# First score panel's opening rows loaded ahead of the role branch, a finer first tile, another order of panels, and a later start of the odd cores' loads

**Profiler page.** How to read it: one execution, slowest core, us unless ns; L and a number is a source line. 1 busy time by engine, 2 the same in 40 slices (tenths; PEclk the granted TensorE clock), 3 DMA queues, 4 the chain that set the end, 5 groups by cost and what they waited for, 6 DMA issues and landing times.

```text
span 878.6 us, 15119 instructions; the slowest of 8 cores (858.5 to 878.6 us)
## 1 busy us (share of the span) xinstructions
PE 842.3 (96%) x5521; PEld 454.6 (52%) x5585; DVE 363.4 (41%) x862; ACT 343.9 (39%) x747; POOL 149.1 (17%) x195
## 2 busy tenths in 40 slices
PE   3999999999999999999999999999999999999993
PEld 1444555555555555555555554444445666655551
DVE  1121254545555545464545555464553000022244
ACT  0211255654656455555555654101222222223334
POOL 6000012221222112122121222001112000001223
PEclk9999999999999999999999999999999999999997
DMA  8999802240522235222450117937903900006224
GB/s 149 172 169 171 147 1 49 50 94 3 97 49 49 45 54 97 49 43 38 114 97 1 36 69 166 285 118 112 176 0 60 215 15 1 1 1 144 97 97 195
DMA packets 13616, 77.45 MB, mean 88 GB/s; under 512 B 1632, under 2 KB 1632, under 8 KB 6624
## 3 DMA queue, kind: packets, MB, share of 16 engines
q0 software_dynamic: 9504, 57.51, 36.4%
q1 hardware_dynamic: 4032, 18.90, 5.5%
HBM read 124.47 MB, written 9.44 MB: 152 GB/s over the span
## 4 chain that ended last, share of the span: by engine, by line
PE 90%; DMA 5%; issue 2%; POOL 1%; DVE 1%; ACT 1%; POOLq 0%; DVEq 0%; ACTq 0%
PE p L247 64%; PE no L247 18%; DMA ws_a<-wsp 5%; PE tb L247 4%; PE aw L247 3%; PE st L247 1%; POOL xfm_a L301 1%; POOL ws_a L301 0%; ACT sqd_a L294 0%; DVE x_a L1172 0%; ACT mv_a L291 0%; POOLq L1388 0%; ACT x_a L291 0%; DVE bst_a L1008 0%; DVE x_a L267 0%
## 5 line engine op out<-in xcount | busy, mean ns | idle before, releaser
L247 PE MATMUL p<-s_a,xfm_a 128*128 128x512 bf16 x1117 | 253.0, 379 | 1.8
L247 PEld LDWEIGHTS p<-s_a,xfm_a 128*128 128x128 bf16 x1152 | 111.2, 98 | 123.9
L555 POOL TENSOR_TENSOR ng_a<-ng_a,gt_a 128x512 f32<-128x512 f32 x36 | 45.7, 1271 | 300.1 <-ACT gt_a L291 244.7
L247 PE MATMUL p<-x2fm_a,s_a 128*128 128x384 bf16 x512 | 87.5, 326 | 0.0
L267 DVE TENSOR_TENSOR awm_a<-aw,cbs 128x1024 bf16<-128x1024 f32 (+1 forms) x38 | 44.4, 1168 | 99.7 <-PE aw L247 99.7
L247 PE MATMUL p<-s_a,ofm_a 128*128 128x512 bf16 x325 | 74.6, 379 | 0.6
L247 PE MATMUL p<-xfm_a,wq_a 128*128 128x384 bf16 x384 | 66.2, 326 | 0.0
L247 PEld LDWEIGHTS p<-x2fm_a,s_a 128*128 128x128 bf16 x512 | 48.4, 97 | 32.1 <-issue 0.6
L247 PE MATMUL p<-xfm_a,wk_a 128*128 128x384 bf16 x384 | 64.4, 326 | 0.0
L247 PE MATMUL no<-s_a,ofm_a 128*128 128x512 bf16 x235 | 54.1, 379 | 0.3
L247 PEld LDWEIGHTS p<-s_a,ofm_a 128*128 128x128 bf16 x336 | 32.1, 98 | 36.1
(11 more groups left out here) (150 smaller groups left out, 1090.1 us busy)
## 6 DMA issues: line engine op xcount, KB each, us to landing
s_a<-w1p POOLq DMA_DIRECT2D x10, 1024.0 KB, 14.5
x_a<-x_main SPq DMA_DIRECT2D x9, 1024.0 KB, 13.0
s_a<-wvp POOLq DMA_DIRECT2D x8, 1024.0 KB, 18.6
s_a<-wgp POOLq DMA_DIRECT2D x8, 1024.0 KB, 12.0
s_a<-wop POOLq DMA_DIRECT2D x8, 1024.0 KB, 13.1
y<-x_a SPq DMA_DIRECT2D x16, 512.0 KB, 2.8
xfm_a<-xt_main POOLq DMA_DIRECT2D x12, 384.0 KB, 23.1
ws_a<-wsp POOLq DMA_DIRECT2D x8, 512.0 KB, 27.3
```

The source lines that it names most:

```text
L247: return t.matmul(out, lhsT, rhs, start=start, stop=stop, is_transpose=tp, skip_group_check=skip)
L555: g_tok[it] = gop(lambda e: e.tensor_tensor(b, b, gt.ap(0, 512), ALU.mult), [sg, n])
```

**Starting point.**

| what | us |
|---|---|
| time, median of 3 runs (lowest, highest) | 878.39 (877.83, 879.69) |
| the profiled execution's own time | 880.18 |
| its span on the slowest core (core 4, role a) | 878.6 |
| spans of the even cores 0, 2, 4, 6 | 877.6, 876.9, 878.6, 878.0 |
| spans of the odd cores 1, 3, 5, 7 | 858.5, 860.5, 859.1, 860.8 |
| PE busy on core 4 | 842.3 (96%) |

**Computes.**

```python
# per sequence (4 of them, 2048 tokens, D = 2048), 16 heads
q, k, v = x @ Wq, x @ Wk, x @ Wv                 # head widths 64, 64, 128
s = clip(x @ Ws, -32, 32)                        # 16 heads x 64 slots = 1024 columns
o = chunk_abc(q, k, v, s)                        # gated slot attention, running over tokens
o = o * rsqrt(mean(o * o) + EPS) * g_norm_weight * silu(x @ Wg)
x = layernorm(x + o @ Wo)
h = relu(x @ W1 + b1); alpha = softmax(h @ W2 + b2)
x = layernorm(x + sum_k alpha_k * (U_k (V_k x))) # 8 experts of rank 64
```

**Change tried.**

- The first 4 contraction steps of Ws panel 0 (512 KB) get a buffer of their own, `ws_first`, and GpSimd issues their load before its role branch. The load of the constants `cfs` on SyncE goes before the branch too.
- The first x tile, and panel 0 with it, comes in pieces of 4, 4, 4, 2, 1 and 1 contraction steps; the second tile in 2, 2, 4, 4, 4.
- Panel 1 is loaded after the second x tile and before the third. TensorE takes tiles 0 and 1 with panel 0, then both with panel 1 (six banks), then tile 2 with panel 0 and with panel 1.
- An odd core runs 60 products on a constant, not 30, before its other loads go out.
- In role a the load of Wg, which waits for panel 0 to be used up, now waits for the later point at which tile 2 has used it.

```diff
+    def given(self, sem):
+        self.n[sem] += 16
+        return (sem, self.n[sem])
...
-    def quarter(self, i, q):
+    def rows(self, i, k0, nk):
         b, w = self.tiles[i]
-        c0, n = b * KC + q * (KC // 4) * w, KC // 4 * w
+        c0, n = b * KC + k0 * w, nk * w
         return self.tile.ap(c0, n), self.dram[:, c0:c0 + n]
...
+    QUARTERS = [(0, 4), (4, 4), (8, 4), (12, 4)]
+    PIECES = [[(0, 4), (4, 4), (8, 4), (12, 2), (14, 1), (15, 1)], [(0, 2), (2, 2), (4, 4), (8, 4), (12, 4)]]
+    def pieces(i):
+        return PIECES[i] if i < 2 else QUARTERS
     def load_x(i):
         fm, n = parts[i]
-        for q in range(4):
-            out, src = fm.quarter(n, q)
+        for q, (k0, nk) in enumerate(pieces(i)):
+            out, src = fm.rows(n, k0, nk)
             xq_tok[(i, q)] = gdma(out, src, f"X{i}{q}")
-            if i == 0:
-                kt0.append(gdma(ws[0].ap(q * QW, QW), sh.wsp[0:128, q * QW:(q + 1) * QW], f"W{q}"))
-
-    t_cf = ydma(cfs.ap(0, 40), sh.cfd, "CF")
+            if i == 0 and q:
+                kt0[k0] = gdma(ws[0].ap(k0 * 512, nk * 512), sh.wsp[0:128, k0 * 512:(k0 + nk) * 512], f"W{q}")
+
+    t_cf = P.given("CF")
...
-        for i in range(30):
-            t_go = mm(ST[:, :], vr[0].ap(0, 128), vr[0].ap(0, 512), True, True, [z], inc=(i == 29))
+        for i in range(60):
+            t_go = mm(ST[:, :], vr[0].ap(0, 128), vr[0].ap(0, 512), True, True, [z], inc=(i == 59))
         P.wait("gpsimd", [t_go])
-    kt0 = []
+    kt0 = {0: P.given("W0")}
     QW = KC // 4 * 512
-    for i in range(3):
+    for i in range(2):
         load_x(i)
     kt1 = [gdma(ws[1].ap(q * QW, QW), sh.wsp[128:256, q * QW:(q + 1) * QW], f"WS{q}") for q in range(4)]
     t_cb = gdma(cbs.ap(0, 1408), sh.cbd, "CB")
-    for i in range(3, len(parts)):
+    for i in range(2, len(parts)):
         load_x(i)
...
+    def ws_ap(panel, k):
+        return ws_first.ap(k * 512, 512) if panel == 0 and k < 4 else ws[panel].ap(k * 512, 512)
+    def s_part(ch, panel, bank, q):
         i, fm, c = ch
-        for k in range(4 * quarter, 4 * quarter + 4):
-            tok = mm(bank[:, :], fm.ap(k, c * 128, 128), ws[panel].ap(k * 512, 512), k == 0, k == KC - 1,
-                     ([xq_tok[(i, quarter)], kt_ws[panel](k)] if k % 4 == 0 else []) + (fr(bank) if k == 0 else []),
-                     inc=(k == KC - 1))
+        k0, nk = pieces(i)[q]
+        for k in range(k0, k0 + nk):
+            w = [xq_tok[(i, q)]] if k == k0 else []
+            if panel == 0:
+                w.append(kt0.get(k))
+            elif k % 4 == 0:
+                w.append(kt1[k // 4])
+            tok = mm(bank[:, :], fm.ap(k, c * 128, 128), ws_ap(panel, k), k == 0, k == KC - 1,
+                     w + (fr(bank) if k == 0 else []), inc=(k == KC - 1))
         return tok
...
-    sets = [[P0, P1, NP], [OB, *AW]]
-    for i, panel in ((0, 0), (1, 0), (2, 0), (0, 1)):
-        banks = sets[(i + panel) % 2]
-        for q in range(4):
-            for n in range(3):
-                ch = seq[3 * i + n]
-                m = s_part(ch, panel, banks[n], q)
-                if q == 3:
-                    s_evict(ch, panel, banks[n], m)
-        if (i, panel) == (2, 0):
-            s0_done = m
+    six = [P0, P1, NP, OB, *AW]
+    def s_quarter(ch, panel, bank, q4):
+        for q, (k0, nk) in enumerate(pieces(ch[0])):
+            if k0 // 4 == q4:
+                m = s_part(ch, panel, bank, q)
+        return m
+    for i in range(2):
+        for q in range(len(pieces(i))):
+            for n in range(3 * i, 3 * i + 3):
+                m = s_part(seq[n], 0, six[n], q)
+                if q == len(pieces(i)) - 1:
+                    s_evict(seq[n], 0, six[n], m)
+    for q4 in range(4):
+        for n in range(6):
+            m = s_quarter(seq[n], 1, six[n], q4)
+            if q4 == 3:
+                s_evict(seq[n], 1, six[n], m)
     set_free(AW2, *fr(AW[0]), *fr(AW[1]))
     rot[0] = 0
+    for ch in seq[6:9]:
+        s_unit(ch, 0)
+    s0_done = sp_done[0]
...
-    for ch in seq[3:9]:
+    for ch in seq[6:9]:
         s_unit(ch, 1)
...
+        sh.ws_first = Tile(nc.alloc_sbuf_tensor_at("wsf", [128, 2048], BF16, offset=sh.base + 168 * 1024), 2048)
...
             @block.sync
             def _(eng):
+                eng.dma_start(out=sh.cfs.ap(0, 40), in_=sh.cfd).then_inc(sh.sems["CF"], 16)
                 run(eng, "sync")
             @block.gpsimd
             def _(eng):
+                eng.dma_start(out=sh.ws_first.ap(0, 2048), in_=sh.wsp[0:128, 0:2048]).then_inc(sh.sems["W0"], 16)
                 run(eng, "gpsimd")
```

More of the change, by code:

```diff
@@ L160, in tile @@
         return Tile(h, cols)
+    ws_first = sh.ws_first
     ws = [tile(f"ws{i}", KC * 512, BF16, at["ws"][i] * K1) for i in range(2)]
@@ L394, in emit @@
     sp_done = [None]
-    kt_ws = [lambda k: kt0[k // 4], lambda k: kt1[k // 4]]
-    def s_part(ch, panel, bank, quarter):
+    def ws_ap(panel, k):
+        return ws_first.ap(k * 512, 512) if panel == 0 and k < 4 else ws[panel].ap(k * 512, 512)
+    def s_part(ch, panel, bank, q):
         i, fm, c = ch
-        for k in range(4 * quarter, 4 * quarter + 4):
-            tok = mm(bank[:, :], fm.ap(k, c * 128, 128), ws[panel].ap(k * 512, 512), k == 0, k == KC - 1,
-                     ([xq_tok[(i, quarter)], kt_ws[panel](k)] if k % 4 == 0 else []) + (fr(bank) if k == 0 else []),
-                     inc=(k == KC - 1))
+        k0, nk = pieces(i)[q]
[7 more added lines that the diff above has]
+                     w + (fr(bank) if k == 0 else []), inc=(k == KC - 1))
         return tok
@@ L416, in s_unit @@
         bank = next_bank(gen)
-        for q in range(4):
+        for q in range(len(pieces(ch[0]))):
             m = s_part(ch, panel, bank, q)
         s_evict(ch, panel, bank, m)
-    sets = [[P0, P1, NP], [OB, *AW]]
-    for i, panel in ((0, 0), (1, 0), (2, 0), (0, 1)):
-        banks = sets[(i + panel) % 2]
-        for q in range(4):
-            for n in range(3):
-                ch = seq[3 * i + n]
-                m = s_part(ch, panel, banks[n], q)
-                if q == 3:
-                    s_evict(ch, panel, banks[n], m)
-        if (i, panel) == (2, 0):
-            s0_done = m
+    six = [P0, P1, NP, OB, *AW]
[15 more added lines that the diff above has]
+                s_evict(seq[n], 1, six[n], m)
     set_free(AW2, *fr(AW[0]), *fr(AW[1]))
     rot[0] = 0
+    for ch in seq[6:9]:
+        s_unit(ch, 0)
+    s0_done = sp_done[0]
     kt_k, kt_q, kt_v, kt_g = [None] * NG, [None] * NG, [None] * NG, [None] * NG
@@ L466, in emit @@
     t_ep = e_tok[(seq[8], 1)]
-    t_x = [xq_tok[(i, q)] for i, (fm, n) in enumerate(parts) if fm is xfm for q in range(4)]
+    t_x = [xq_tok[(i, q)] for i, (fm, n) in enumerate(parts) if fm is xfm for q in range(len(pieces(i)))]
     if not NPF:
@@ L1367, in build_program @@
         names = (["MM", "VE", "SC", "GP", "CB", "CF", "XP", "UT", "WS0", "WS1", "WS2", "WS3"]
-                 + [f"W{i}" for i in range(4)]
-                 + [f"X{i}" for i in range(9)] + [f"X{i}{q}" for i in range(5) for q in range(4)]
+                 + [f"W{i}" for i in range(6)]
+                 + [f"X{i}" for i in range(9)] + [f"X{i}{q}" for i in range(5) for q in range(6)]
                  + [f"R{i}{j}" for i in range(5) for j in range(2)] + ["OD0", "OD1"])
```

**Effect.** Change in run time: -0.37%.

The kernel after took 875.94 us (median), the kernel before 879.16 us in the same comparison: a ratio of 0.9963, 95% interval [0.9952, 0.9973], about 3.2 us. Two of the eight executions of the kernel after fell in a slower state with a lower granted clock (955.0 and 1011.2 us); they count in its median and not in the ratio, and the median of the other six is 875.69 us. The profiled execution after took 876.09 us, with even cores at 873.5 to 874.5 us and odd cores at 862.6 to 865.1 us.

A forecast was written before the change was run, and what follows sets the result against it. The prediction took the even cores to set the end, their TensorE waiting only for Ws loads (16.7 us on core 4). Gains 1.0 + 1.9 + 1.5 - 0.3 + 0.2 = 4.3 us gave 874.1 us, range 872.0 to 876.3.

The forecast's parts named there:

- The even cores set the end, and what the opening gives back reaches it: Whole kernel: odd cores finish some 18 us earlier, so time saved in the even cores' opening should reach the end.
- Practically never idle: TensorE on core 4 after the score stage: practically no idling, its 16.7 us of load waits all falling in that stage.
- First term: Opening loads: moving 512 KB ahead of the branch brings the first tile's end forward by about 1 us.
- Second term: First tile's end: a last piece of one contraction step leaves 3 of 12 products; 9, or 1.9 us, move under loads.
- 0.3 us for more and shorter loads: Opening loads: a cost of 0.3 us taken off for two more pairs of loads with short rows.
- Third term: Tile 0: three waits for panel 1, 1.5 us, vanish; six chunks use each panel quarter and it loads earlier.
- Holding the odd cores longer: Odd cores' start: holding their loads back longer saves perhaps 0.2 us; the 30 added products cost them about 6.5 us.
- The rival: Second tile's 48 products: TensorE idling between small pieces stays at its lower clock, 10 us lost, 884 us; chance of slower 0.04.

**Why the prediction was right in size and wrong in one of its reasons.**

The kernel became 3.2 us faster (ratio 0.9963 [0.9952, 0.9973], 875.94 us); the forecast was 874.1 us with a range of 872.0 to 876.3. Two causes carry most of the gain. Moving the 20 KB load of the constants `cfs` ahead of the branch, done alone on the kernel before, saved 1.4 us (ratio 0.9984 [0.9975, 0.9993]). The finer pieces of the first two x tiles, taken back alone from the kernel after, cost 1.4 us at the end of the score stage, which is where an even core's first Q product starts (ratio to before 0.9982 instead of 0.9963). A third cause, about 1 us, is that TensorE no longer waits for panel 1, the second half of Ws. Loading the first 512 KB of Ws ahead of the branch gave nothing and cost some 0.4 us. These add up to about 3.4 us, as an estimate from runs on different kernels, against 3.2 measured.

- **"The even cores set the end, and what the opening gives back reaches it": held.** In every profile of this case the even cores end 796.6 to 797.1 us (mean of four) behind the end of the score stage, and that came sooner by 3.9 us on the mean, of which about 1 us belongs to a long profiled execution of the kernel before. "Practically never idle" behind the opening is too strong: PE was busy for 777 of the 796 us from 82 us on, but as much after the change. The odd cores became 2 to 7 us later (862.6 to 865.1 us, from 858.5 to 860.8) and still end 8 us ahead.
- **First term, an earlier stream of loads because 512 KB of Ws go out ahead of the branch, 1.0 us: cause wrong, size near by luck. This is the step that failed.** The first product came 1.0 us sooner on the mean of the even cores (11.95 to 10.93 us), in single profiles. But with the Ws rows put back behind the branch it came at 10.43 us, and the end of the score stage 0.4 us earlier still. Two things stand against the early rows: core 4 issues the first x piece at 4.12 instead of 3.17 us, and its stream moves 135 GB/s from 6 to 7 us beside the odd core's copy of the same load, 203 without it. What sped the stream up is a line that the prediction passed over, the load of `cfs`. Issued at 2.63 us, 0.6 us ahead of the first x piece, it left the even cores' DMA at 6 to 49 GB/s from 5 to 6 us; issued at 1.08 us on the otherwise unchanged kernel, 135 to 147 GB/s were moved there, and the first product came at 10.26 us. It happened to be moved in the same change. Without its 1.4 us the time would have been about 877.3 us, an estimate from the two measured times, outside the range. What the early rows do while `cfs` is still late was not tried.
- **Whether it was the small load or the VectorE memsets that it releases** was tried both ways. With the load left late and the memsets moved behind the first loads or ahead of them, the time was that of the kernel before (ratios 0.9995 and 1.0002). With the memsets ahead, at 2.9 to 3.0 us, they stand where the moved load puts them (3.0 to 3.2 us), so only the place of the load is left as a difference. How 20 KB in 144 packets hold the stream back for over a microsecond is not shown. The Trainium skill, "SBUF — State Buffer", section "SBUF: two separate sides", names a way in which VectorE can stop loads that GpSimd issues, by a lock that some of VectorE's faster modes take. Whether these memsets run in such a mode no run here shows; moving them saved no time.
- **Second term, 9 of the first tile's products moved under the loads, 1.9 us, less 0.3 us for more and shorter loads: held.** The wait ahead of the tile's last quarter, 1.6 us on every even core, went, and when both first tiles were loaded in four equal quarters again it came back and the score stage ended 1.4 us later. With the fine pieces no wait for a load is left behind the third quarter, so the wait is all there was to gain; the 0.3 us by itself no run shows.
- **Third term, 1.5 us of waits for panel 1: gone, but mis-sized.** 1.5 us was the figure of core 4, the slowest; the four even cores had 1.1 us on the mean. The reason given, the new order of tiles and panels, is half of it. With the old order alone put back (the third x tile loaded and used ahead of panel 1) no wait returned, nor with 30 products instead of 60 holding the odd cores back. With both undone the score stage ended 1.1 us later, the time was 876.65 us (ratio to before 0.9973), and waits of 0.4 to 1.0 us were back. Either part covers the other.
- **Holding the odd cores longer, 0.2 us: by itself not told from nothing.** With 30 products put back the score stage ended 0.1 us later in a single profile and the time was 875.58 us (ratio 0.9964). Its price is 3 to 7 us on the odd cores, which costs nothing as long as they end first.
- **Why 874.1 was too low by 1.8 us.** About 0.8 us is the starting point: the sum was taken off the median of three runs, 878.39 us, and eight runs had 879.16. The rest is the gain itself, 3.2 instead of 4.3 us. The sum was read from the slowest core of one execution that took 880.18 us, 1.0 us over the median of before; its first product started at 12.35 us where cores 0 and 2 had 11.7 and 11.5. That core gained 4.7 us at the end of the score stage, the mean of four 3.9.
- **The rival, TensorE falling to its lower clock between small pieces: did not happen.** The granted clock of core 4 is 1.00 in every stretch of the opening. Its first 8 products took 3.57 us before and after the change alike, for a reason that no run here shows, and from the second quarter on 8 take 1.89 us in both.

**What to carry to other kernels.**

Look at what else is issued when the first large load starts: 20 KB issued 0.6 us ahead of it cost 1.4 us here, and half a megabyte moved forward gave nothing. Ask whether every core needs an early load: here the even cores' loads slowed while the odd cores fetched their own copy (135 against 203 GB/s); an early load on the even cores alone was not tried. Size a gain by the mean over the cores that set the end, not by the slowest one of a single execution, compare that execution's spans with the others before trusting its landmarks, and undo the parts one by one and in pairs: two parts that each look worthless may be covering for each other.

**What the runs showed that was not expected.**

The 512 KB load issued ahead of the branch delays more than other loads. On the four odd cores VectorE's first instruction in the branch ran at 6.0 to 6.3 us before, at 8.9 to 10.5 us with the early Ws rows, and at 6.2 to 6.6 us with those rows put back; with the small load of `cfs` alone ahead of the branch it stayed at 6.1 to 6.7 us. Odd core 1 after, then with the Ws rows behind the branch:

```profile
10.09 2.17 DVE L295 MEMSET vr_b<- 128x528 bf16 x4 [10.09 <-issue]
```

```profile
6.40 2.17 DVE L295 MEMSET vr_b<- 128x528 bf16 x4 [6.40 <-issue]
```

"issue" says that the engine waited for nothing that the profile shows; that it was fetching its instructions behind the load was not tried.
